# Top-64 masking of a step's last two tiles moves from VectorE to GpSimd in the next step, with the projection and feed-forward placed later

**Profiler page.** How to read it: one execution, slowest core, us unless ns; L and a number is a source line. 1 busy time by engine, 2 the same in 40 slices (tenths; PEclk the granted TensorE clock), 3 DMA queues, 4 the chain that set the end, 5 groups by cost and what they waited for, 6 DMA issues and landing times. The chain is left out here.

```text
span 4298.6 us, 84207 instructions
## 1 busy us (share of the span) xinstructions
PE 3490.2 (81%) x19208; PEld 2591.6 (60%) x19208; DVE 3828.3 (89%) x22223; ACT 2171.9 (51%) x7514; POOL 2455.3 (57%) x4788
## 2 busy tenths in 40 slices
PE   6888888888888888888888888888888867889688
PEld 3666666656666666566666666666666645754477
DVE  6999999999999999999999999999999964359733
ACT  3555555555555555555555555555555533335242
POOL 4666677777767666677666667776776641000100
PEclk7777778888888777888878877777878767989699
DMA  3111111111111111111111111111111101000001
GB/s 96 28 28 28 28 28 28 28 28 28 28 27 28 28 28 28 28 28 28 28 28 28 27 27 27 27 28 28 27 26 29 26 15 46 18 7 1 11 11 34
DMA packets 180502, 117.23 MB, mean 27 GB/s; under 512 B 74788, under 2 KB 173735, under 8 KB 180007
## 3 DMA queue, kind: packets, MB, share of 16 engines
q1 hardware_dynamic: 179238, 111.81, 13.0%
q10 hardware_dynamic: 768, 0.03, 0.0%
HBM read 23.20 MB, written 2.62 MB: 6 GB/s over the span
## 5 line engine op out<-in xcount | busy, mean ns | idle before, releaser
L702 DVE MATCH_REPLACE8 left<-top,left 128x112 f32<-128x112 f32 (+17 forms) x5408 | 1407.9, 266 | 0.0
L716 DVE MAX8 top<-left 128x8 f32<-128x112 f32 (+18 forms) x5600 | 1366.8, 283 | 3.5
L632 ACT COPY pT<-bank 128x128 f32<-128x128 f32 (+11 forms) x1536 | 345.0, 265 | 885.2 <-PE bank L560 879.3
L560 PE MATMUL bank<-spost,e 128*128 128x128 f32 (+15 forms) x2816 | 608.0, 354 | 205.2 <-POOL spost L824 205.2
L560 PEld LDWEIGHTS bank<-spost,e 128*128 128x128 f32 (+15 forms) x2816 | 411.8, 204 | 409.5 <-POOL spost L824 245.3
L553 PE MATMUL bank<-gathered,pre 128*128 128x40 f32 (+31 forms) x2048 | 549.0, 396 | 76.5 <-DMA gathered<-dots 49.7
L807 POOL TENSOR_SCALAR below<-mixed,top 128x136 f32<-128x136 f32 (+8 forms) x576 | 562.1, 987 | 6.3 <-DVE top L716 6.3
L822 POOL TENSOR_TENSOR rtotal<-total,minus_one 128x2 f32<-128x2 f32 x512 | 379.7, 742 | 316.3 <-ACT e L617 180.5
L553 PEld LDWEIGHTS bank<-gathered,pre 128*128 128x128 f32 x2048 | 387.4, 231 | 191.0 <-issue 101.5
L824 POOL TENSOR_SCALAR spost<-post,rtotal 128x128 f32<-128x128 f32 x1024 | 393.9, 395 | 123.1 <-PE bank L560 77.2
L702 DVE MATCH_VALUE_LOAD left<-top,left 128x8 f32 x5408 | 399.3, 74 | 4.9
(11 more groups left out here) (192 smaller groups left out, 6838.4 us busy)
## 6 DMA issues: line engine op xcount, KB each, us to landing
pick<-kept SPq DMA_DIRECT2D x32, 208.0 KB
gathered<-dots SPq DMA_DIRECT2D x32, 144.0 KB
gathered<-dots SPq DMA_DIRECT2D x32, 140.0 KB
gathered<-dots SPq DMA_DIRECT2D x32, 136.0 KB
gathered<-dots SPq DMA_DIRECT2D x32, 132.0 KB
v<-in_mem_v SPq DMA_DIRECT2D x32, 128.0 KB, 2.3
gathered<-dots SPq DMA_DIRECT2D x32, 128.0 KB
ew<-in_ew SPq DMA_DIRECT2D x16, 256.0 KB
```

The lines of the kernel that those rows point to most:

```text
L560: last = nc.tensor.matmul(post_bank[n % 2][base(k):base(k) + m, k * P:(k + 1) * P], powers(n)[:, j:j + m], spost[:, n % 2, :], start=True, ...
L632: last = act.copy(pT[half][k][rows, :, at:at + ROWS], post_bank[n % 2][rows, k * P:(k + 1) * P].rearrange("p (h i) -> p h i", i=ROWS))
L702: at[n] = link(dve.match_replace(to, top[:, n % TOPS, r - 8:r], remaining(n, r - 8), TAKEN))
L716: found = dve.max(top[:, n % TOPS, r:r + 8], remaining(n, r))
```

**Old kernel.**

- time, median of 3 runs: 4298.78 us (4273.34 to 4309.58)
- profiled execution, time: 4300.33 us
- profiled execution, span: 4298.6 us
- mean granted TensorE clock: 0.815
- VectorE busy: 3828.3 us, 89%
- TensorE busy: 3490.2 us, 81%
- GpSimd busy: 2455.3 us, 57%
- ScalarE busy: 2171.9 us, 51%

**Computes.**

```python
# attention stage, twice for each of 16 sequences (DEPTH=2, T=256, H=16, DH=64, MKV=32, TOPK=64)
q, k, v = x @ wq, x @ wk, x @ wv                       # 16 heads; 32 memory keys and values put ahead
dots = jnp.einsum('bhid,bhjd->bhij', q, k) * SCALE
dots = jnp.einsum('bhij,hk->bkij', dots, pre)          # heads mixed
dots = jnp.where(causal, neg, dots)
vk = jax.lax.top_k(dots, TOPK)[0][..., -1:]            # 64th largest of each row
dots = jnp.where(dots < vk, neg, dots)
attn = jax.nn.softmax(dots, axis=-1)
attn = jnp.einsum('bhij,hk->bkij', attn, post)         # heads mixed again
x = attn @ v @ wo + bo + x
x = ff_block(layer_norm(x)) + x                        # 128 -> 512 -> 128, gelu
# then, on the 16 sequences: mixture of experts, linear attention, mixture of experts
```

**Patch.**

- The last pair is treated like the others: GpSimd marks and cuts it at t = 0 of the next step, ScalarE takes its exponential there, and VectorE's masking and its semaphores go. At t <= 4 GpSimd cuts ahead of `pool_spost`.
- `top` has twelve places instead of eight.
- av1 moves on TensorE from t = 2 and 6 to t = 4 and 8, and its copies on ScalarE from t = 4 and 10 to t = 6 and 12; wo1 from t = 10 to 12; turn_ff and up from 14 to 16; down from 16 to 18.
- VectorE adds wo1's output at (14, 56) instead of (14, 24), and down's at (18, 56) instead of (18, 40); GpSimd's norm of the feed-forward stands at t = 16 instead of 14.

ScalarE runs side jobs ahead of the exponentials at t <= 10, behind them at t > 10; this rule is not changed.

```diff
--- before.py
+++ after.py
@@ -24,7 +24,7 @@
 EPS = 1e-5
 MASKED = -(2.0 ** 126)
 TAKEN = -3.0e38
-DR, XS, ES, TOPS = 8, 8, 4, 8
+DR, XS, ES, TOPS = 8, 8, 4, 12
 LOW, EARLY = 10, 12
 FILL = 16
 FIRST_HIGH = LOW
@@ -57,21 +57,12 @@
 
 def is_cut(n):
 
-    return TOPK < width(n % TILES) and not is_last(n)
+    return TOPK < width(n % TILES)
 
 
 def cuts(n):
 
     return sum(1 for i in range(TILES) if is_cut(i)) * (n // TILES) + sum(1 for i in range(n % TILES) if is_cut(i))
-
-
-def is_last(n):
-
-    return n % TILES >= TILES - 2
-
-
-def lates(n):
-    return 2 * (n // TILES) + max(n % TILES - (TILES - 2), 0)
 
 
 def wides(n):
@@ -144,10 +135,10 @@
 
     plan = {t: [] for t in range(TILES)}
     for n in range(4):
-        plan[2 + n // 2 * 4 + av_delay + n // 2 * av_delay].append(("av1", n))
-    plan[10].append(("wo1", 0))
-    plan[14] += [("turn_ff", 0), ("up", 0), ("up", 1)]
-    plan[16].append(("down", 0))
+        plan[4 + n // 2 * 4 + av_delay].append(("av1", n))
+    plan[12].append(("wo1", 0))
+    plan[16] += [("turn_ff", 0), ("up", 0), ("up", 1)]
+    plan[18].append(("down", 0))
     for n in range(4):
         plan[18 + n // 2 * 6 + av_delay].append(("av0", n))
     plan[20].append(("turn_qkv", 0))
@@ -166,7 +157,7 @@
 MIX_PLAN, LOW_PLAN, POST_PLAN = mix_plan(), low_plan(), post_plan()
 POSTS_FIRST, SIDES_FIRST = 4, 10
 FIRST_LOWS = 6
-ADD_WO0, ADD_WO1, ADD_DOWN, QKV_NEW = (4, 8), (14, 24), (18, 40), (20, 24)
+ADD_WO0, ADD_WO1, FINISH, ADD_DOWN, QKV_NEW = (4, 8), (14, 56), 16, (18, 56), (20, 24)
 BRING, KMEM, VMEM = 16, 18, 22
 LEAD = 4
 PLAN = side_plan(0)
@@ -310,11 +301,9 @@
         s_low = sem("s_low")
         s_e = sem("s_e")
         s_elow = sem("s_elow")
-        s_elast = sem("s_elast")
         s_thr = sem("s_thr")
         s_below = sem("s_below")
         s_cut = sem("s_cut")
-        s_sum = sem("s_sum")
         s_spost = sem("s_spost")
         s_post = sem("s_post")
         s_p = sem("s_p")
@@ -425,17 +414,8 @@
                 if n >= 0:
                     if is_low(n):
                         eng.wait_ge(s_elow, lows(n + 1))
-                    elif is_last(n):
-                        eng.wait_ge(s_elast, lates(n + 1))
                     else:
-                        eng.wait_ge(s_e, highs(n + 1) - lates(n + 1))
-
-            def summed(eng, n):
-
-                if is_last(n):
-                    eng.wait_ge(s_sum, lates(n + 1))
-                else:
-                    exp_done(eng, n)
+                        eng.wait_ge(s_e, highs(n + 1))
 
             def pe_dots(pe, s, half, h):
                 bank, full = acquire(pe, s, (f"dots{half}", h))
@@ -602,7 +582,7 @@
                     last = next((m for m in range(n - 1, -1, -1)
                                  if m % TILES >= EARLY and wides(m) == wides(n) - XS), -1)
                 if last >= 0:
-                    summed(act, last)
+                    exp_done(act, last)
                 if is_low(n):
                     act.mul(scores(n), mix_bank[k % 2][:, 0:w], -1.0).then_inc(s_x, 1)
                 else:
@@ -613,11 +593,8 @@
                     act.wait_ge(s_cut, cuts(n + 1))
                 if not is_low(n):
                     act.wait_ge(s_nmax, highs(n + 2) // 2 if n % 2 == 0 else highs(n + 1) // 2)
-                    if is_cut(n):
-                        act.activation(powers(n), scores(n), ACT.Exp, bias=column(nmax, n),
-                                       accum_out=column(total, n)).then_inc(s_e, 1)
-                        return
-                    act.activation(powers(n), scores(n), ACT.Exp, bias=column(nmax, n)).then_inc(s_elast, 1)
+                    act.activation(powers(n), scores(n), ACT.Exp, bias=column(nmax, n),
+                                   accum_out=column(total, n)).then_inc(s_e, 1)
                     return
                 act.wait_ge(s_low, lows(n + 1))
                 act.activation(powers(n), scores(n), ACT.Exp, bias=column(nmax, n), scale=-1.0,
@@ -714,7 +691,7 @@
                         if not is_low(n) and r == (TOPK * 3 // 4 if n in again else TOPK // 2):
                             dve.wait_ge(s_dve, both_at[n])
                         found = dve.max(top[:, n % TOPS, r:r + 8], remaining(n, r))
-                        if is_cut(n) and r + 8 > cut(n % TILES):
+                        if r + 8 > cut(n % TILES):
                             found.then_inc(s_thr, 1)
                         else:
                             at[n] = link(found)
@@ -727,16 +704,6 @@
                         dve_wo(dve, s - 1, 0, (s - 1) % 2)
                     for n in lowering(s, (t, r)):
                         dve_low(dve, n)
-                for n in picky:
-                    if is_cut(n):
-                        continue
-                    c = cut(n % TILES)
-                    exp_done(dve, n)
-                    dve.wait_ge(s_dve, at[n])
-                    dve.scalar_tensor_tensor(
-                        out=powers(n), in0=scores(n), scalar=top[:, n % TOPS, c:c + 1], in1=powers(n),
-                        op0=ALU.is_ge, op1=ALU.mult, accum_out=column(total, n)).then_inc(s_sum, 1)
-
             def dve_stats(dve, s, kind, source):
                 k = norms(s, kind) - 1
                 for t in range(TT):
@@ -815,8 +782,8 @@
 
             def pool_spost(pool, n):
                 if n % 2 == 0:
-                    summed(pool, n)
-                    summed(pool, n + 1)
+                    exp_done(pool, n)
+                    exp_done(pool, n + 1)
                     wait(pool, s_spost, n + 2 - TILES)
                     pair = slice(n % TILES, n % TILES + 2)
                     pool_link(pool, pool.tensor_tensor(rtotal[:, pair], total[:, pair], minus_one[:, :], ALU.pow))
@@ -907,15 +874,12 @@
                     act.wait_ge(s_zero, ZEROED)
                     for n in range(0, tiles, 2):
                         s, t = n // TILES, n % TILES
-                        if t == TILES - 2:
-                            act_exp(act, n)
-                            act_exp(act, n + 1)
                         for k in mixing(s, t):
                             act_copy(act, k)
                         if t <= SIDES_FIRST:
                             for name, k in planned(ACT_PLAN, s, t):
                                 act_side(act, s, name, k)
-                        if t and is_cut(n - 2):
+                        if n and is_cut(n - 2):
                             act_exp(act, n - 2)
                             act_exp(act, n - 1)
                         if t == TILES - 2:
@@ -931,6 +895,8 @@
                         if t > POSTS_FIRST:
                             for k in posting(s, t):
                                 act_probs(act, k)
+                    act_exp(act, tiles - 2)
+                    act_exp(act, tiles - 1)
                     act_probs(act, tiles - 2)
                     act_probs(act, tiles - 1)
                     for name, k in LAST_JOBS:
@@ -977,7 +943,7 @@
                     dve_down(dve, STEPS)
 
                 def pool_finish(pool, s, at=None):
-                    if (s, "ff") in ln_order and at in (None, ADD_WO1[0]):
+                    if (s, "ff") in ln_order and at in (None, FINISH):
                         pool_norm(pool, s, "ff", z[:, (s - 1) % 2, :], xh)
 
                 def pool_prepare(pool, s, at=None):
@@ -1022,14 +988,14 @@
                     pool.wait_ge(s_spread, SPREAD)
                     for s in range(STEPS):
                         for t in range(0, TILES, 2):
-                            done_now = [TILES * s + k for k in (t - 2, t - 1) if t and is_cut(k)]
-                            if t <= POSTS_FIRST:
-                                for n in posting(s, t):
-                                    pool_spost(pool, n)
+                            done_now = [n for n in (TILES * s + t - 2, TILES * s + t - 1) if n >= 0 and is_cut(n)]
                             for n in done_now:
                                 pool_below(pool, n)
                             for n in done_now:
                                 pool_cut(pool, n)
+                            if t <= POSTS_FIRST:
+                                for n in posting(s, t):
+                                    pool_spost(pool, n)
                             pool_finish(pool, s, t)
                             pool_prepare(pool, s, t)
                             for k in mixing(s, t):
@@ -1037,6 +1003,10 @@
                             if t > POSTS_FIRST:
                                 for n in posting(s, t):
                                     pool_spost(pool, n)
+                    for n in (tiles - 2, tiles - 1):
+                        pool_below(pool, n)
+                    for n in (tiles - 2, tiles - 1):
+                        pool_cut(pool, n)
                     pool_spost(pool, tiles - 2)
                     pool_spost(pool, tiles - 1)
                     pool_finish(pool, STEPS)
```

**Estimate beforehand.** VectorE, 89% busy, was taken to bound the attention steps. Saving 2.7 us a step against a 3.7 to 5.8 us wait for wo1 gave a net loss of 30 to 100 us: likeliest 4345 us, range 4230 to 4420.

**After the run.** The kernel now needs 10.2% more time.

The changed kernel takes 4737.86 us (median of 4 runs, 4726.34 to 4754.63) against 4296.87 us of before (4 runs): ratio 1.1021, 95% interval 1.0983 to 1.1059, 441 us slower. The profiled execution spans 4752.9 us at a mean granted clock of 0.779.

A forecast was written before the change was run, and what follows sets the result against it.

The forecast's parts named there:

- one new wait, that for wo1: VectorE's addition of wo1's output: asked for at 1589.6, there at about 1595.4 or 2 us less; wait 3.7 to 5.8 us a step.
- the saving: VectorE, per step: masking and accumulator reads 1.8 us, wait ahead of them 0.9; 2.7 us a step, 86 us over 32 steps.
- the sum as it stood: VectorE's wait for wo1, 3.7 to 5.8 us a step, against 2.7 saved: net loss 1 to 3 us a step, 30 to 100 us.
- The late mixing of tiles 18 and 19: TensorE: the v products behind wo1 also delay the mixing for these tiles; no size given.
- The masking and VectorE's wait ahead of it: VectorE, last pair: both go, 1.8 us and 0.9 us a step, adding nothing to VectorE's own work.
- GpSimd, marking and cutting the last pair first: Start of the next step: mark and cut take 4.0 us and somewhat more; GpSimd and ScalarE about 4 us later through t = 0 to 12.
- The second copy of av1's result: ScalarE: moves behind the exponentials of tiles 10 and 11; cut 1589.4, exponentials 1.2, copy 0.6, then wo1, about 1595.4.

**Why the direction was right and the size wrong.**

**Main cause: the feed-forward stands one pair of tiles later in the program order of three engines, while VectorE adds its result only two rounds later.** (The feed-forward's jobs are GpSimd's norm and TensorE's turn_ff, up and down; down gives its output. Ahead of it stand the output projection's two halves, wo0 and wo1. VectorE takes the output of each back, by an addition.) With turn_ff, up, down and their norm alone put back into the changed kernel, it took 4474 us instead of 4738: 264 of the 441 us. VectorE waits 317 us for down in the changed kernel, 9.7 us a step but for the last; with the feed-forward put back it waited once, 12.5 us, in the last step, as before the change. In one step of each kernel the chain from the layer norm's statistics to down's output grew from 17.0 to 24.3 us, and VectorE's own work over that distance shrank from 17.1 to 15.3 us; with the feed-forward put back the chain took 14.3 us and down came about 1 us ahead of being asked for.

**The step that failed: no term for down.** The prediction added up one new wait, that for wo1, against the saving, and ended there. It never followed the chain on from wo1 through statistics, norm, turn_ff, up and down to the second addition. That wait measured 9.7 us a step, and the one for wo0's output, also without a term, 1.0. By the measured 5.7 us for wo1 less the forecast saving of 2.7, the sum as it stood gives 3.0 us a step, 96 us, and that is within the 30 to 100 us forecast; the two missing terms add 334 us (302 for down, 32 for wo0).

Before the change the chain to down had little slack. In one step down's last matmul ended at 1605.47 us and VectorE took it at 1605.56. Over the first 31 steps the output was taken within 0.4 us of being ready in 16, and 1.5 to 4.4 us after it in 15. A chain with so little slack, moved by one iteration of three engines, was the largest price in the change, and the slack could be read from the trace of before. The late mixing of tiles 18 and 19, named in the prediction in passing with no number, is what this chain ran into: GpSimd reaches the norm at t = 16 only after 5.56 us of waiting for those tiles' scores, which TensorE makes behind wo1 and the v products. The norm then starts 11.4 us after the statistics, before it was 2.8. The granted clock is not the reason: from wo1's addition to down's it was 0.87 in that step and 0.81 in the one of before. (In 16 of the first 31 steps of the changed kernel it was 0.75, and the chain 1.8 us longer still.)

**What was forecast rightly.** The masking and VectorE's wait ahead of it were to go, and both are gone. That GpSimd, marking and cutting the last pair first, would be late with what follows, and that VectorE would wait for wo1, was also right. With the masking moved alone, all side work at its old places, the kernel took 4428 us against 4292, and VectorE waited 2.7 to 4.3 us a step for wo1, 3.5 on average. Before, wo1's output had been ready 2.8 us early on average (in one step at 1584.91 us, taken at 1587.43). The wait for wo1 in the changed kernel was forecast at 3.7 to 5.8 us; it was 4.6 to 4.8 us in 21 of the first 31 steps and 6.7 to 8.0 in ten, 5.7 on average.

**A misread line, and luck.** That figure was reached partly by a wrong way. The second copy of av1's result was said to move behind the exponentials of tiles 10 and 11. It stays at t = 10, ahead of the exponentials of its pair, at 1532.17 us in one step. wo1 is late by its own place instead: it stands on TensorE at t = 12, behind the posts of tiles 8 and 9, which waited 2.89 us for GpSimd's scaled matrix, and behind the mixing of tiles 16 and 17, and starts at 1536.98 us in that step. That the two ways give about the same time is luck. With av1 and wo1 alone put back the kernel took 4642 us, 96 less, and the wait for wo1 was gone (0.4 us in the first 31 steps).

**The saving was over-counted.** It was put at 86 us, 58 of work and 28 of waiting. With the masking moved alone, VectorE's busy time fell by 21 us instead of the 60 that the masking had taken; in the changed kernel it fell by 40. In the former, some min and max of two halves of a row, two inputs in SBUF, grew: one of 128 x 124 from 420 to 566 ns, one of 128 x 132 from 360 to 549, where one of 128 x 128 stayed at 283. By line, the re-sortings of the halves took 17 us more, the negated maxima 12, the extractions 14 (operations that overlap count twice in this). The prediction took the work as removed, and nothing else as slowed.

**The two halves.** The later places alone, with VectorE still masking, cost 270 us (4563 against 4292); GpSimd's masking alone 136 us. Each half loses by itself, so neither made the other worth while. Later additions hardly rescued the masking either: with the old places and both of VectorE's additions at the later rounds it took 4401 us, 28 less than with the additions at their old places. How the last 105 us above the kernel before divide among wo0 (32 us of waits in the first 31 steps), the causal mask, the statistics and slower operations was not isolated.

**To carry to other kernels.**

On engines with fixed program order a job placed one iteration later is later by whatever stands in that iteration on every engine of its chain, here 7 us for a norm and three products, and not by its own length. Before moving work off the busiest engine, list each value that this engine takes back, with the time at which it was ready and the time at which it was taken, over several steps: here one such chain had 0.4 us of slack or less in half of the steps, and VectorE's waits for it came to 0.8 us in 31 steps. Then follow every moved chain to its last consumer; the first wait found is not the whole price.

**What the runs showed of the hardware.**

VectorE's MAX8 and MATCH_REPLACE8, one tensor input each, kept their times within 1 ns on average (283 and 284 ns, 266 and 267) whatever GpSimd did; with the masking moved alone they took 4.2 us more in 1519 and 3.1 us more in 1411. The two-input TENSOR_TENSOR of 128 x 124 that takes the min went from 420 to 566 ns. The trace tells which of them were slow. Of the 64 of this shape (a max and a min in each of 32 steps) 48 started while GpSimd's cut was running, itself an operation of two SBUF inputs, and took 571 ns on average; the other 16 took 279. Before the change 38 started in a cut, at 454 ns, and the other 26 took 272. So both more of them met the cut, and those that did lost more.

The Trainium skill, page "SBUF — State Buffer", section "Who interferes with whom", says that a VectorE instruction with two SBUF inputs contends with a GpSimd instruction that reads SBUF, and one with a single input outside the 2-port modes does not. The rows of 128 x 124, of MAX8 and of MATCH_REPLACE8 agree with it. Those of 128 x 128 do not show it: 14 started in a cut and took 286 ns, against 283 for the others. The one-input negation of the maxima (TENSOR_SCALAR, 128 x 2) grew from 176 to 208 ns on average; with the masking moved alone it took 156 ns with GpSimd idle at its start and 300 when it started in a cut. No run here varied GpSimd's work alone.
